# A state-space mixer with routed experts: another order of loads, squares and convolutions in the first two expert steps

### What is the reference?

```python
xn = _layernorm(x, axis=-1)
s = _L0_attn_ref(xn, ...)   # state-space mixer
g = _silu(_L0_ffn_ref(xn, ...))  # experts
x = x + s * g
# _L0_attn_ref:
zxbcdt = u @ W_in.T             # z (512), xBC (640), dt (4 heads)
xc = causal convolution of xBC, 4 taps, per channel
xBC = silu(xc + b_conv)
y = scan over tokens with decays exp(A dt), + x * D
g = y * silu(z); y = g * rsqrt(mean(g * g) + EPS) * norm_w
return y @ W_out.T
# _L0_ffn_ref: 8 experts, 2 choices per token, 256 slots per expert
h = jax.nn.gelu(jnp.einsum('ecd,edh->ech', disp, fc1_w) + fc1_b[:, None, :], approximate=False)
eo = jnp.einsum('ech,ehd->ecd', h, fc2_w) + fc2_b[:, None, :]
```

### Which lines change?

The DMA queue issues the decay store, the turned slots of expert 1 and the second four turned tiles of xn ahead of the first weights of expert 2, which then come directly ahead of those of expert 3. On ScalarE the squares of expert 2 stand behind the gelus of expert 1; the taps 5 and 6 come ahead of the cast, the gelu table load ahead of the taps 8 and 9, and the scaling of the output weights behind expert 3's cast. On VectorE convolution 5 stands ahead of expert 2's scales. On TensorE the sum over partitions for expert 2 moves behind projection 6, and the one for expert 3 into the first half of `fc2(1)`.

```diff
--- before.py
+++ after.py
@@ -390,12 +390,12 @@
                              ).then_inc(xn_stored, 16)
             turn_xn(0)
             sp.dma_start(wout[:, :, :], w_out_t.rearrange("(h p) d -> p h d", p=P)).then_inc(wout_loaded, 16)
-            sp.wait_ge(w1_split, 1)
-            load_w1(2)
             sp.wait_ge(decay_t_ready, 1)
             sp.dma_start(decay_dram, decay_t[:, :]).then_inc(decay_stored, 16)
             turn_slots(1)
             turn_xn(1)
+            sp.wait_ge(w1_split, 1)
+            load_w1(2)
             sp.wait_ge(w1_split, 2)
             load_w1(3)
             sp.wait_ge(decay_stored, 16)
@@ -673,7 +673,6 @@
                 A.activation(moe_s[:, t, :], moe[:, t, :], ACT.Silu).then_inc(moe_silu, 1)
 
             gelus(0)
-            square_w1(2)
             first_tap(3)
             first_tap(4)
             for e in range(E):
@@ -686,27 +685,29 @@
                 if e == 2:
                     bias_rows(2)
                 if e == 0:
+                    square_w1(2)
+                    first_tap(5)
                     act.wait_ge(moe_cleared, 16 * TOKENS // (4 * P))
                     act.wait_ge(gates_known, 1)
                     bias_rows(0)
+                    first_tap(6)
                 if e == 1:
                     square_w1(3)
-                    scale_wout()
                 if e + 2 < E:
                     high_w1(e + 2)
+                if e == 1:
+                    scale_wout()
                 if e + 1 in SPLIT:
                     high_w2(e + 1)
                 if e == 0:
-                    first_tap(5)
-                    first_tap(6)
                     conv_silu(0)
                     conv_silu(1)
                     first_tap(7)
                     for j in range(2, 5):
                         conv_silu(j)
+                    A.activation(nothing[:, 1:2], nothing[:, 0:1], ACT.Gelu)
                     first_tap(8)
                     first_tap(9)
-                    A.activation(nothing[:, 1:2], nothing[:, 0:1], ACT.Gelu)
                 if e == 1:
                     bias_rows(1)
                 if 1 <= e and e + 3 < E:
@@ -1127,6 +1128,8 @@
                     finish_mix(b)
                 if e == 3:
                     sum_heads(0)
+                if e == 0:
+                    convolve([5])
                 if e + 2 < E:
                     scales(e + 2)
                 elif e == E - 2:
@@ -1140,7 +1143,6 @@
                 if e + 2 < E:
                     low_w1(e + 2)
                 if e == 0:
-                    convolve([5])
                     convolve([6])
                 if e == 2:
                     scan_mix(1)
@@ -1327,6 +1329,8 @@
                     pe.wait_ge(eo_ready, (e - 1) * CH + h + 1)
                 dst, rows = bank[FC1_BANKS[h]][:, 0:DM], slice(h * P, (h + 1) * P)
                 for f in range(FT):
+                    if (e, h, f) == (1, 0, FT - 2):
+                        weight_squares(3)
                     if e in SPLIT:
                         if f % 2 == 0:
                             pe.wait_ge(hid_split, (splits_to(e) - 1) * FT // 2 + f // 2 + 1)
@@ -1417,7 +1421,7 @@
             for e in range(E):
                 if e + 1 < E:
                     fc1(e + 1, range(CH))
-                    if e not in (1, 3):
+                    if e not in (0, 1, 3):
                         weight_squares(e + 2)
                     if e in (4, 6):
                         row_sums(e // 2 - 1)
@@ -1427,13 +1431,12 @@
                 if e == 0:
                     project_x(5)
                     project_x(6)
+                    weight_squares(2)
                 if e in (2, 3, 5):
                     mixed((e - 1) // 2)
                 fc2(e, 0)
                 if e == 0:
                     project_x(7)
-                if e == 1:
-                    weight_squares(3)
                 if e == 3:
                     row_sums(0)
                 fc2(e, 1)
```

### What does the profiler show before the change?

The page is one execution under the profiler, slowest core; times in us unless marked ns, Lnnn a source line. Parts: engine busy times, 40 slices in busy tenths (PEclk is TensorE's granted clock), DMA queues, the critical chain, the costliest instruction groups (busy, mean ns, idle before and its releaser), DMA issues.

```text
span 180.2 us, 3180 instructions
## 1 busy us (share of the span) xinstructions
PE 171.2 (95%) x1113; PEld 138.4 (77%) x1113; DVE 134.8 (75%) x324; ACT 132.8 (74%) x221; POOL 59.9 (33%) x70
## 2 busy tenths in 40 slices
PE   5899989998999999999999999999999999999992
PEld 6767445584857678889888898888899888889781
DVE  0783999899929799390997067699967889896685
ACT  2257799989898589999989899489799467071150
POOL 7198004730300077133038012600280330336050
PEclk9999999999999999999999999999999999999999
DMA  4899996464899999899979943995392280052546
GB/s 142 283 419 408 374 159 179 139 254 87 155 314 302 163 376 210 233 314 307 162 216 286 289 60 68 283 274 165 105 246 29 68 223 0 2 57 33 120 158 218
DMA packets 34896, 35.50 MB, mean 197 GB/s; under 512 B 14040, under 2 KB 30912, under 8 KB 34880
## 3 DMA queue, kind: packets, MB, share of 16 engines
q1 hardware_dynamic: 30944, 30.83, 61.5%
q0 software_dynamic: 3072, 4.14, 15.2%
q10 hardware_dynamic: 864, 0.33, 0.9%
HBM read 26.94 MB, written 5.26 MB: 179 GB/s over the span
## 4 chain that ended last, share of the span: by engine, by line
PE 60%; DVE 12%; DMA 11%; issue 7%; ACT 4%; POOL 2%; SPq 1%; POOLq 0%; DVEq 0%; ACTq 0%
PE bank L1338 21%; PE bank L1313 19%; PE bank L1217 4%; DMA slots<-xn_rows,gather_i 3%; PE bank L1368 3%; PE bank L1334 3%; DMA x_sb<-x 2%; DMA moe_rows<-eo,row_i 2%; DMA w<-moe_rows 2%; PE bank L1381 2%; POOL slots L487 2%; PE bank L1188 2%; DVE hid L888 2%; PE bank L1369 1%; DMA slots_t<-slots 1%
## 5 line engine op out<-in xcount | busy, mean ns | idle before, releaser
L1313 PE MATMUL bank<-slots_t,w1s 128*128 128x256 f16 x384 | 44.3, 273 | 1.0 <-DMA slots_t<-slots 0.5
L508 POOL DMA_INDIRECT moe_rows<-eo,row_i x16 | 27.5, 1721 | 47.1 <-DVE eo L1075 44.3
L1338 PE MATMUL bank<-w,hid 128*128 128x256 f32 x192 | 43.1, 380 | 0.0
L1313 PEld LDWEIGHTS bank<-slots_t,w1s 128*128 128x128 f16 x384 | 37.2, 99 | 7.2 <-DMA slots_t<-slots 1.0
L635 ACT ACTIVATE hid<-bank,b,fc_back 128x256 f32<-128x256 f32 x64 | 34.8, 572 | 10.0 <-PE bank L1313 6.7
L1338 PEld LDWEIGHTS bank<-w,hid 128*128 128x128 f32 x192 | 35.9, 190 | 4.8
L487 POOL DMA_INDIRECT slots<-xn_rows,gather_i x16 | 17.9, 1118 | 51.6 <-DMA slots_t<-slots 41.5
L979 DVE SCALAR_TENSOR_TENSOR w1s<-w,to_half,w1s 128x2048 f16<-128x2048 f32 x8 | 18.7, 2344 | 5.7 <-ACT w1s L570 5.7
L994 DVE SCALAR_TENSOR_TENSOR conv<-bank,taps,conv 128x510 f32<-128x510 f32 (+2 forms) x30 | 21.8, 744 | 0.9
L570 ACT ACTIVATE w1s<-w,to_half 128x2048 f16<-128x2048 f32 x8 | 16.1, 2008 | 0.6 <-DVEq L939 0.6
L551 ACT ACTIVATE w1s<-w 128x2048 f16<-128x2048 f32 x8 | 15.2, 1895 | 0.0
(11 more groups left out here) (203 smaller groups left out, 260.4 us busy)
## 6 DMA issues: line engine op xcount, KB each, us to landing
w<-fc_w SPq DMA_DIRECT2D x16, 1024.0 KB, 7.1
decays<-decay_rows SPq DMA_DIRECT2D x4, 512.0 KB, 5.7
x_sb<-x SPq DMA_DIRECT2D x2, 512.0 KB, 5.8
moe_rows<-eo SPq DMA_DIRECT2D x2, 512.0 KB, 12.4
b<-fc_b SPq DMA_DIRECT2D x8, 128.0 KB, 8.1
xn_rows<-xh SPq DMA_DIRECT2D x2, 512.0 KB, 8.2
w<-x SPq DMA_DIRECT2D x1, 1024.0 KB, 5.6
w<-moe_rows SPq DMA_DIRECT2D x4, 256.0 KB, 3.3
```

The costliest lines, as they stand in the source:

```text
L508: G.indirect_dma_start(out=moe_dram, out_offset=bass.IndirectOffsetOnAxis(ap=row_i[:, h, e:e + 1].bitcast(U32), axis=0), in_=eo[:, u, h, : ...
L1313: last = T.matmul(dst, w1s[:, e % 2, a, k, f * P:(f + 1) * P], slots_t[:, e % 2, b, k, :], start=(k == 0 and (a, b) == PRODUCTS[0]), stop= ...
L1338: last = T.matmul(dst, hid[:, e % 2, f, rows], w2[:, e % 3, f, :], start=(f == 0), stop=(f == FT - 1))
```

### How long did it take before?

| what | before |
|---|---|
| time, median of 3 runs | 181.63 us |
| profiled execution | 181.99 us, span 180.2 us |
| TensorE (PE) busy | 171.2 us, 95% |
| VectorE (DVE) busy | 134.8 us, 75% |
| ScalarE (ACT) busy | 132.8 us, 74% |
| granted TensorE clock | 9 tenths or more in all 40 slices |
| squares of first weights (L551) | 1,895 ns each, and 0.19 us to read the sum |
| high half, cast (L570) | 2,008 ns each |
| low half (L979) | 2,344 ns each |
| one step of a convolution (L994) | 744 ns, three for each projection |
| first tap (L597) | 680 ns each |
| scaling of the output weights (L627), four | 1.69 us |
| eight scans of step 0 (L1030, L1032) | 68.07 to 71.79 us |
| table load for the gelus (L709) | 1.28 us at 64.40 us |

### Faster or slower?

New time over old: 1.0187, so slower.

| | before | changed |
|---|---|---|
| time, median of 4 runs | 181.62 us | 184.81 us (184.0 to 186.68) |
| ratio, 95% interval | | 1.0187 (1.0136 to 1.0239) |
| profiled execution | 181.99 us, span 180.2 us | 184.90 us, span 183.1 us |
| TensorE busy | 171.2 us | 172.6 us |
| expert 2's squares begin | 41.47 us | 50.98 us |

A forecast was written before the change was run, and what follows sets the result against it. TensorE was taken to bound the kernel; late expert 2 squares would cost 2.3 to 3.0 us, with 0.9 us from closed gaps already inside, shaded to 2.1 us. It predicted 183.7 us, from 182.2 to 185.0, slower with chance 0.77.

The forecast's parts named there:

- two gaps of TensorE: Waits before expert 1's first products (0.48 us) and the late projections (0.44 us); both were to go, about 0.9 us.
- The path: Expert 2's late squares delay VectorE's and ScalarE's work until expert 3's gelus, with 2.3 to 3.0 us lost.
- low half: VectorE's second half of expert 2's weights after the cast, forecast to begin near 57.6 to 58.2 us, not 52.91.
- the shading: Lowering the expected loss from 2.3 to 3.0 us to 2.1 us, as some steps may overlap better.
- The sum: Delays added up to TensorE's fifth tile of expert 3: 2.3 to 3.0 us lost, the 0.9 us gain already inside.
- One term: Expert 2's weight load, issued only near 45 us, may land at 50 to 50.5 us.
- their range: Expert 3's gelus on ScalarE were to begin at 83.2 to 83.9 us, where they had begun at 80.14.
- The rival path to a faster kernel: Load lands well before the gelus end, VectorE's slack absorbs the later chain: near 180.7 us; chance of faster 0.17.

### Why the prediction got the mechanism and missed the size

The main cause of the loss is that expert 2's squares began at 50.98 us instead of 41.47: they were put behind expert 1's gelus, and the load of the weights they need, now issued behind the transposes at 44.96 us, landed 1.84 us after those gelus ended. VectorE's and ScalarE's lists carried the delay to expert 3's gelus (ScalarE's step that empties the `fc1` banks), which began at 83.47 us instead of 80.14 and which TensorE then waited for. With load, squares and convolution put back the kernel took 182.07 us, a ratio of 1.0005 to before; with only the convolution put back and load and squares left late it took 184.73 us, against 184.81 for the whole change.

- **The gain was real and was kept nowhere.** The forecast closed two gaps of TensorE, 0.48 and 0.44 us, with a gather landing 2.5 us earlier. The gather took 2.81 instead of 5.91 us, both gaps closed, and TensorE reached the late projections (5 and 6) at 48.35 instead of 50.03 us, 0.28 us of that by an earlier start of the whole execution. It then waited 2.02 us for the squares.
- **The path was named rightly.** The forecast took the loss through the late squares, convolution 5, scales, cast, low half, convolutions and scans to expert 3's gelus. It had those gelus at 83.2 to 83.9 us and the fifth of TensorE's eight tiles of `fc1(3)` at 83.7 to 84.4; the trace has 83.47 and 84.11, where before had 80.14 and 81.4. In two kernels whose load landed later than in the changed one, the squares began 0.47 and 0.69 us later and the gelus 0.47 and 0.70 us later; with the load back in its place 1.94 us earlier and 1.91 us earlier, in the profiled execution. The Trainium skill says on the page "PSUM — Partial Sum Buffer", in "Engine vs sequencer instructions", that ScalarE's and VectorE's queues are strictly first in, first out. The trace agrees: with load and squares put back, TensorE had the sum for the scales done at 45.3 us, and VectorE still stood 3.44 us for tap 5 and took the scales at 54.06 us, behind convolution 5 in its list.
- **The step that failed is the shading.** The sum gave 2.3 to 3.0 us lost, and the forecast took 2.1 "as some steps may overlap better". No row stood behind that. The fifth tile came 2.7 us late (3.0 without the earlier start of 0.28 us), the profiled executions lie 2.91 us apart (3.19 without it), and the medians 3.19: the sum's upper end was the better forecast, and the range's top of 185.0 us lay too close to the 184.81 us median.
- **One term was too small.** The load was put at 50 to 50.5 us, 5 to 5.5 us after its issue; it took 5.99 us and landed at 50.95, convolution 5 began at 53.66 us, forecast at 52.5 to 53.1, and the scales of expert 3 at 74.55, forecast at 73.8 to 74.5. In three further kernels with the same order of loads it took 6.29, 6.8 and 7.04 us, and the squares began at 51.00, 51.45 and 51.67 us. In the kernel before it took 4.9 us. Now the load of expert 3's weights, as large, is issued directly behind it; whether that lengthens it isn't shown.
- **That the gelus fell inside their range is in part luck.** The low half began at 58.66 us, forecast at 57.6 to 58.2. From there to expert 3's scales the forecast allowed 16.2 us, 0.4 more than its own terms add up to (15.8); it took 15.9. From these scales to the gelus it allowed 9.4 us and it took 8.9, so some steps did overlap better. Both errors hid the late load.
- **One loss wasn't foreseen and didn't move the end in the traces.** TensorE's 2.02 us wait and the 1.6 us that the products after it lost at half clock are the largest items in its own row of work. With the wait filled by repeated products, the products after it took 3.70 us instead of 5.21 by the timeline, and the kernel took 185.70 us; with the sum moved so that TensorE didn't wait, it stood 3.39 us for a convolution instead, and the kernel took 185.60 us.
- **A second cost hid under the first.** With load and squares put back, but convolution 5 still ahead of the scales, the kernel took 183.26 us, a ratio of 1.008: VectorE waited for tap 5 and the cast began at 54.80 us, not 50.89. Expert 3's gelus at 81.65 us, against 80.61 with the convolution put back too, make this 1.0 us; with load and squares late the same move is worth 0.17 us (83.47 to 83.30): the cast begins 2.11 us earlier, but the convolution's 2.2 us then stand behind the low half in VectorE's list.
- **The rival path to a faster kernel** needed the load to land well before expert 1's gelus end. It landed 1.84 us after them.

What stays open is the split of the loss between load and squares. With the load alone put back the profiled execution took 183.06 us, as fast as the one with the squares put back too (183.10): by these two traces the load is worth 1.9 us of the gelus' start and the place of the squares nothing. But the other executions took 184.63, 185.02 and 185.84 us, and their traces aren't at hand: by the medians (184.83, and 183.26 with the squares put back too) the load alone is worth nothing.

### What carries over to other kernels?

When a load is moved back in the queue, find its first reader in the changed order and add up that engine's list from there to the point where the busiest engine next waits for it; gaps closed on the busiest engine ahead of that point were worth nothing here. Where two moves delay the same list, put back each alone and both together, since the smaller one can be hidden by the larger. When such a sum comes out of rows, don't shade it without a row that says which step overlaps.

### What did the runs show of the hardware?

TensorE's clock fell after a wait of 2 us. The stretches of the changed kernel (from:to, us; then busy time and count of PE, PEld, DVE, ACT and POOL, the granted clock, the DMA share and GB/s):

```profile
43.00:53.10 10.10, 8.10 (x62) 5.79 (x60) 5.29 (x8) 7.38 (x13) 1.00 (x1) 1.00 0.94 290
53.30:56.50 3.20, 3.20 (x9) 2.66 (x10) 2.70 (x7) 1.62 (x4) 0.00 (x0) 0.50 1.00 263
56.50:58.60 2.10, 2.10 (x11) 1.71 (x11) 0.03 (x1) 1.98 (x1) 0.00 (x0) 0.98 1.48 304
```

The clock was 1.00 up to the end of the wait, 0.50 for the 3.2 us after it, and then nearly full again. The kernel with only the convolution put back shows the same after a wait of 1.97 us: 0.50 from 53.4 to 56.5 us. The Trainium skill's page "TensorE: Matmul & The Clock Gate", in "What's actually happening", gives two states, 1.2 and 2.4 GHz; the 0.50 and 1.00 of these stretches agree. In the kernel with the sum moved, a longer wait had no such effect (the same view):

```profile
60.70:64.08 3.38, 0.00 (x1) 0.03 (x1) 3.31 (x5) 2.80 (x5) 2.48 (x2) 1.00 0.35 88
64.08:65.40 1.32, 1.32 (x7) 0.61 (x8) 1.29 (x3) 1.30 (x3) 0.00 (x0) 1.00 0.99 410
```

TensorE stood 3.38 us, and the products after it ran at a granted clock of 1.00. So in these runs the length of the wait alone did not tell whether the clock would fall. The other surprise is how little it cost: in the traces, 1.6 us of slow products moved expert 3's gelus, and with them the end, by nothing. What the clock cost in the executions without a trace stays open: the changed kernel took 184.00, 184.72, 184.90 and 186.68 us at mean granted clocks of 0.997, 0.991, 0.990 and 0.982.
